# Variance offset moved off GpSimd, silu instructions placed by a rule, and new step orders in a fused conv, attention and mixture-of-experts kernel

**Profiler page.** One profiled execution on the slowest core, in us unless ns is written; L12 is line 12 of the kernel. 1 busy time (PEld: TensorE's weight loads), 2 busy tenths in 40 slices (PEclk: granted clock), 3 DMA queues, 4 the chain that ended last, 5 costly groups with the idle time before them and its releaser, 6 DMA issues.

```text
span 189.0 us, 4278 instructions
## 1 busy us (share of the span) xinstructions
PE 175.8 (93%) x1429; PEld 125.6 (66%) x1438; DVE 128.4 (68%) x452; ACT 123.4 (65%) x244; POOL 91.5 (48%) x237
## 2 busy tenths in 40 slices
PE   7999998998988968898999999999999999999994
PEld 3645555674755735886687687767768876977782
DVE  0535896678777976877798888886575676277432
ACT  2127499698998899597859869946856746101440
POOL 6493688755555755465745655175152343011000
PEclk9999999999999999999999999999999999999999
DMA  6990000000000081054000081009029180650000
GB/s 178 344 340 6 3 3 0 3 2 0 3 0 0 10 194 33 0 146 88 0 2 5 7 222 31 0 7 220 5 67 211 42 201 0 161 127 28 0 29 28
DMA packets 6933, 12.99 MB, mean 69 GB/s; under 512 B 1040, under 2 KB 5504, under 8 KB 6016
## 3 DMA queue, kind: packets, MB, share of 16 engines
q1 hardware_dynamic: 6608, 12.57, 25.2%
q10 hardware_dynamic: 304, 0.16, 0.3%
HBM read 11.44 MB, written 1.28 MB: 67 GB/s over the span
## 4 chain that ended last, share of the span: by engine, by line
PE 53%; ACT 21%; issue 7%; DVE 7%; POOL 6%; DMA 4%; SPq 1%; ACTq 0%; DVEq 0%; POOLq 0%
PE moe_ps L762 12%; PE rest_ps L779 10%; ACT EB_ L861 5%; PE rest_ps L643 5%; PE ffn_ps L694 4%; DMA WB<-w_dram 3%; ACT L875 3%; PE rest_ps L503 2%; PE rest_ps L730 2%; PE conv_ps L553 2%; PE ffn_ps L503 2%; POOL rstd L1260 2%; ACT L841 1%; PE rest_ps L666 1%; PE rest_ps L651 1%
## 5 line engine op out<-in xcount | busy, mean ns | idle before, releaser
L762 PE MATMUL moe_ps<-HWT,val_sb 128*128 128x256 f32 x128 | 32.8, 380 | 0.0
L779 PE MATMUL rest_ps<-XTT,keys_sb 128*128 128x256 f32 x112 | 30.0, 390 | 0.4 <-DVE HWT L1200 0.4
L762 PEld LDWEIGHTS moe_ps<-HWT,val_sb 128*128 128x128 f32 x128 | 23.8, 190 | 3.5 <-DVE HWT L1209 0.4
L1200 DVE SCALAR_TENSOR_TENSOR HWT<-rest_ps,WB 128x512 f32<-128x512 f32 x28 | 19.2, 685 | 9.2 <-PE rest_ps L779 5.6
L779 PEld LDWEIGHTS rest_ps<-XTT,keys_sb 128*128 128x128 f32 x112 | 19.1, 190 | 4.5 <-DVE HWT L1200 2.0
L1258 POOL TENSOR_SCALAR var<-mv 128x2 f32<-128x2 f32 x24 | 5.3, 223 | 32.8 <-DVE mv L967 32.1
L1260 POOL TENSOR_TENSOR rstd<-var,minushalf 128x2 f32<-128x2 f32 x24 | 16.9, 703 | 2.0
L861 ACT ACTIVATE EB_<-rest_ps 128x1024 f32<-128x1024 f32 x16 | 16.4, 1026 | 1.0 <-PE sc_ps L630 0.8
L861 ACT ACTIVATE EB_<-sc_ps 128x1024 f32<-128x1024 f32 x16 | 16.4, 1025 | 0.7 <-PE rest_ps L630 0.5
L643 PE MATMUL rest_ps<-EB_,PA 128*32 128x256 f32 x256 | 16.3, 384 | 0.4 <-ACT EB_ L861 0.4
L694 PE MATMUL ffn_ps<-w2T_sb,HID 128*128 128x128 f32 x128 | 16.2, 280 | 0.4 <-ACT HID L881 0.2
(11 more groups left out here) (198 smaller groups left out, 417.6 us busy)
## 6 DMA issues: line engine op xcount, KB each, us to landing
WB<-w_dram SPq DMA_DIRECT2D x28, 256.0 KB, 4.4
XT<-in_xT SPq DMA_DIRECT2D x8, 128.0 KB, 4.6
out<-OB SPq DMA_DIRECT2D x8, 128.0 KB, 2.5
X<-in_x SPq DMA_DIRECT2D x7, 128.0 KB, 4.6
keys_raw<-in_keys SPq DMA_DIRECT2D x1, 512.0 KB, 5.3
val_sb<-in_values SPq DMA_DIRECT2D x1, 512.0 KB, 6.1
pb_sb<-in_pb SPq DMA_DIRECT2D x1, 464.0 KB, 4.8
w2T_sb<-in_w2T SPq DMA_DIRECT2D x1, 256.0 KB, 4.8
```

The lines of the kernel that those rows point to most:

```text
L762: last = mm(moe_ps[:, 0:N], val_sb[:, k, :], HWT[:, k % 4, :], start=(k == 0), stop=(k == EB - 1), skip_group_check=True)
L779: last = mm(hidden_ps[0][:, i * N:(i + 1) * N], keys_sb[:, k * EPB:(k + 1) * EPB, :].rearrange("p e h -> p (e h)"), XTT[:, b % 4, :], star ...
L1200: V.scalar_tensor_tensor(out=HWT[:, half, :].rearrange("p i n -> p (i n)"), in0=hidden_ps[0][:, :], scalar=0.0, in1=WB[:, b % 2, 2 * q:2 * ...
```

**Old kernel.**

| What | Value |
|---|---|
| time, median of 3 | 190.39 us (190.13 to 192.16) |
| the profiled execution | 190.81 us, span 189.0 us |
| TensorE busy | 175.8 us (93%) |
| VectorE busy | 128.4 us (68%) |
| ScalarE busy | 123.4 us (65%) |
| GpSimd busy | 91.5 us (48%) |
| chain that ended last | PE 53%, ACT 21%, issue 7%, DVE 7%, POOL 6%, DMA 4% |
| granted TensorE clock | full in all 40 slices of the span |

**Reference program.**

```python
def conv(x):                       # per image, 256 positions
    f, g, hh = xf @ Wf + bf, xf @ Wg + bg, xf @ Wh + bh
    attn = softmax(einsum('bnd,bmd->bnm', f, g))
    return gamma * (attn @ hh) @ Wv + bv + xf

def attn(x):                       # 8 heads of 16
    c = cos(x + theta); proj = cumprod(c), with proj[0] = prod(c[1:])
    a = softmax(proj @ proj.T / 4) @ proj
    x1 = layernorm(x + a @ W_comb.T + b_comb)
    q = cos(x1[..., :8]) * cos(phi)
    return layernorm(x1 + relu(q @ W1.T + b1) @ W2.T + b2)

def moe(x):                        # 32 experts of 32 hidden units, the best two
    sel = sigmoid(x @ expert_sel.T); w = top_2(sel)
    return einsum('teh,te,ehv->tv', relu(einsum('td,edh->teh', x, keys)), w, values)

x = conv(x); t = x + attn(ln(x)); out = t + moe(ln(t))
# a layernorm divides by sqrt(var + 1e-5)
```

**Modification.** VectorE adds the offset to the variance of three norms, right behind the statistics, so that GpSimd's part of a norm is one instruction, the power. For the norm after the attention the tile Z gets a 129th column with the constant sqrt(128 * 1e-5), so that ScalarE's scaled sum of squares already holds the offset. The nine silu steps with places of their own are gone; instead a silu is issued right before a sine if an exp stands between this sine and the one before it in the order. All engines get new orders, TensorE's with 282 places for 281.

```diff
+ZEPS = math.sqrt(128 * EPS)
 ORDER = {
     "tensor": {
-        "attn_quad0": (49, 74, 106, 130, 153, 175, 198, 220),
+        "attn_quad0": (49, 74, 105, 132, 155, 177, 199, 220),
...
     "scalar": {
-        "conv_scores": (2, 4, 15, 26, 42, 67, 88, 111),
+        "conv_scores": (2, 4, 13, 24, 40, 63, 82, 103),
-        "sin_table": (5, 8, 60, 61, 74, 85, 94, 115, 167),
-        "proj_cos": (11, 20, 36, 50, 76, 95, 103, 126),
+        "proj_cos": (10, 18, 34, 48, 69, 86, 97, 119),
-        "attn_pair0": (17, 27, 45, 65, 86, 104, 123, 140),
+        "attn_pair0": (15, 25, 43, 61, 80, 98, 115, 132),
-        "attn_pair3": (22, 33, 49, 69, 91, 109, 130, 143),
+        "attn_pair3": (20, 31, 47, 66, 85, 102, 122, 135),
-        "ffn_cos": (34, 52, 71, 93, 116, 127, 147, 157),
+        "ffn_cos": (32, 49, 68, 88, 109, 117, 138, 148),
-        "moe_select": (54, 75, 96, 119, 134, 148, 158, 164),
+        "moe_select": (52, 70, 90, 111, 126, 139, 149, 156),
...
-        Z = sb("Z", [P, 2, TB, C])
-        ZQ = sb("ZQ", [P, TB, C])
+        Z = sb("Z", [P, 2, TB, C + 1])
+        ZQ = sb("ZQ", [P, TB, C + 1])
...
+            def sine_set(step, b):
+                order = ORDER["scalar"]
+                at = order[step][b]
+                sines = [p for name in ("prep_phi", "proj_cos", "ffn_cos") for p in order[name] if p < at]
+                exps = [p for name in ("conv_scores", "attn_pair0", "attn_pair1", "attn_pair2", "attn_pair3") for p in order[name] if p < at]
+                if not sines:
+                    act.wait_ge(s_ones_set, 5)
+                if not sines or max(exps, default=-1) > max(sines):
+                    fn(turned[:, len(sines):len(sines) + 1], minushalf[:, 0:1], ACT.Silu)
...
             def ffn_cos(b):
+                sine_set("ffn_cos", b)
                 act.wait_ge(s_q_frac, b + 1)
...
-                    last = fn(ZQ[:, t, :], Z[:, b % 2, t, :], ACT.Square, accum_out=zsq[:, b, t:t + 1])
+                    last = fn(ZQ[:, t, :], Z[:, b % 2, t, :], ACT.Square, scale=1.0 / math.sqrt(C), accum_out=zsq[:, b, t:t + 1])
...
                     last = V.bn_aggr(mv[:, which, b, t, :], st[:, which, b, t, :])
                 last.then_inc(mvs, 1)
+                dve.wait_ge(mvs, b + 1)
+                V.tensor_scalar(var[:, which, b, :], mv[:, which, b, :, 1], EPS, times, ALU.add, ALU.mult).then_inc(vs, 1)
...
+            G.memset(Z[:, :, :, C:C + 1], ZEPS).then_inc(s_ones_set, 1)
...
-            def rsqrt(b, which, mvs, vs, rs, times=1.0):
-                pool.wait_ge(mvs, b + 1)
-                G.tensor_scalar(var[:, which, b, :], mv[:, which, b, :, 1], EPS, times, ALU.add, ALU.mult).then_inc(vs, 1)
+            def rsqrt(b, which, vs, rs):
                 pool.wait_ge(vs, b + 1)
                 G.tensor_tensor(rstd[:, which, b, :], var[:, which, b, :], minushalf[:, :], ALU.pow).then_inc(rs, 1)
...
                 pool.wait_ge(s_z_sq, b + 1)
-                G.tensor_scalar(var[:, 1, b, :], zsq[:, b, :], 1.0 / C, EPS, ALU.mult, ALU.add).then_inc(s_z_var, 1)
-                pool.wait_ge(s_z_var, b + 1)
-                G.tensor_tensor(rstd[:, 1, b, :], var[:, 1, b, :], minushalf[:, :], ALU.pow).then_inc(s_z_rstd, 1)
+                G.tensor_tensor(rstd[:, 1, b, :], zsq[:, b, :], minushalf[:, :], ALU.pow).then_inc(s_z_rstd, 1)
```

More of the change, by code:

```diff
@@ L26 @@
     "tensor": {
[L27 to L48, removed]
[3 rows of a table removed]
-        "moe_output": (170, 200, 218, 236, 252, 261, 275),
-        "attn_quad0": (49, 74, 106, 130, 153, 175, 198, 220),
-        "attn_quad1": (61, 82, 109, 134, 156, 179, 202, 222),
-        "last_keys": (272, 274, 276, 278),
-        "last_turn": (271,),
@@ L57 @@
-        "last_spread": (273,),
-        "last_out": (277, 279, 280, 281),
-        "warm": (2, 3, 4, 5, 6, 7, 8, 9, 10, 12, 13, 15, 16, 17, 18, 20, 21, 24, 25, 28, 29, 32, 33, 34, 35, 36, 37, 45, 46, 47, 48, 50, 51, 54, 55, 56, 57, 58, 59, 63, 64, 65, 66, 67, 72, 77, 78, 79, 88, 89, 90, 91, 93, 94, 95, 99, 100, 104, 105, 112, 115, 118, 119, 124, 185, 193, 243, 244, 246, 247, 262, 263, 265, 269),
+        "conv_project": (0, 2, 31, 42, 68, 119, 146, 166),
+        "conv_stack": (11, 19, 39, 51, 83, 133, 154, 178),
@@ new lines @@
+        "conv_scores": (14, 22, 43, 69, 98, 135, 156, 180),
+        "conv_turn": (21, 33, 50, 75, 107, 137, 159, 186),
+        "prep_sel": (26,),
+        "conv_output": (25, 37, 55, 84, 109, 140, 161, 190),
+        "prep_keys": (32, 38),
+        "attn_transpose": (44, 72, 100, 129, 150, 175, 196, 212),
+        "attn_context0": (70, 85, 110, 138, 163, 183, 206, 226),
+        "attn_context1": (71, 86, 111, 142, 164, 185, 207, 227),
+        "attn_turn": (73, 92, 118, 145, 167, 188, 211, 233),
@@ new lines @@
+        "attn_back": (76, 96, 124, 149, 171, 192, 214, 237),
+        "attn_combine": (80, 101, 127, 152, 173, 194, 217, 240),
+        "prep_w1": (87,),
+        "ffn_transpose": (95, 120, 144, 168, 195, 216, 234, 252),
+        "ffn_hidden0": (97, 125, 147, 170, 197, 218, 236, 254),
+        "ffn_hidden1": (102, 128, 151, 174, 201, 221, 239, 257),
+        "ffn_output": (106, 131, 157, 182, 205, 223, 242, 259),
+        "moe_transpose": (112, 139, 162, 189, 210, 229, 247, 264),
+        "moe_select": (117, 141, 165, 193, 213, 231, 250, 267),
@@ new lines @@
+        "moe_pair0": (134, 169, 198, 215, 235, 251, 261),
+        "moe_spread": (130, 148, 184, 208, 228, 241, 256),
[3 rows of a table added]
+        "moe_output": (172, 200, 222, 238, 253, 262, 276),
+        "attn_quad0": (49, 74, 105, 132, 155, 177, 199, 220),
+        "attn_quad1": (56, 82, 108, 136, 158, 181, 203, 224),
+        "last_keys": (273, 275, 277, 279),
+        "last_turn": (272,),
+        "last_spread": (274,),
+        "last_out": (278, 280, 281, 282),
+        "warm": (1, 3, 4, 5, 6, 7, 8, 9, 10, 12, 13, 15, 16, 17, 18, 20, 23, 24, 27, 28, 29, 30, 34, 35, 36, 40, 41, 45, 46, 47, 48, 52, 53, 54, 57, 58, 59, 60, 61, 62, 63, 64, 65, 66, 67, 77, 78, 79, 81, 88, 89, 90, 91, 93, 94, 99, 103, 104, 113, 114, 115, 116, 121, 122, 123, 126, 187, 219, 245, 246, 248, 263, 265, 266, 268),
@@ L60 @@
     },
     "scalar": {
-        "conv_project": (0, 1, 6, 16, 25, 62, 82, 102),
-        "conv_scores": (2, 4, 15, 26, 42, 67, 88, 111),
-        "conv_turn": (3, 9, 19, 30, 47, 70, 89, 114),
-        "prep_sel": (10,),
-        "prep_keys": (12, 14),
-        "sin_table": (5, 8, 60, 61, 74, 85, 94, 115, 167),
-        "proj_cos": (11, 20, 36, 50, 76, 95, 103, 126),
-        "proj_split": (13, 23, 39, 56, 80, 99, 107, 129),
-        "prep_phi": (7,),
[5 rows of a table removed]
-        "attn_back": (28, 40, 57, 79, 100, 118, 136, 151),
@@ L77 @@
-        "ffn_norm": (31, 44, 64, 83, 110, 121, 138, 153),
-        "ffn_cos": (34, 52, 71, 93, 116, 127, 147, 157),
[L79 to L83, removed]
-        "moe_select": (54, 75, 96, 119, 134, 148, 158, 164),
-        "moe_spread": (63, 81, 112, 131, 144, 154, 160),
@@ L86 @@
-        "last_keys": (166, 168, 169, 170),
+        "conv_project": (0, 1, 8, 14, 23, 57, 75, 96),
+        "conv_scores": (2, 4, 13, 24, 40, 63, 82, 103),
+        "conv_turn": (3, 7, 16, 28, 45, 65, 84, 107),
+        "prep_sel": (5,),
+        "prep_keys": (9, 11),
+        "proj_cos": (10, 18, 34, 48, 69, 86, 97, 119),
+        "proj_split": (12, 21, 37, 54, 72, 92, 101, 121),
+        "prep_phi": (6,),
[5 rows of a table added]
+        "attn_back": (26, 38, 55, 76, 93, 110, 127, 143),
+        "ffn_norm": (29, 42, 60, 79, 104, 113, 130, 145),
@@ new lines @@
+        "ffn_cos": (32, 49, 68, 88, 109, 117, 138, 148),
+        "prep_w1": (35,),
+        "ffn_transpose": (36, 53, 73, 91, 112, 128, 141, 150),
+        "ffn_hidden0": (39, 56, 74, 94, 114, 129, 142, 151),
+        "ffn_hidden1": (41, 58, 78, 95, 118, 131, 144, 153),
+        "moe_transpose": (50, 67, 87, 108, 125, 137, 147, 154),
+        "moe_select": (52, 70, 90, 111, 126, 139, 149, 156),
+        "moe_spread": (59, 77, 105, 123, 136, 146, 152),
+        "last_keys": (158, 159, 160, 161),
@@ L87 @@
         "last_onehot": (155,),
-        "last_turn": (165,),
+        "last_turn": (157,),
     },
     "vector": {
[L91 to L111, removed]
[4 rows of a table removed]
-        "moe_output": (103, 129, 146, 162, 174, 181, 189, 193),
+        "conv_project": (0, 2, 9, 16, 29, 57, 79, 102),
+        "conv_stack": (3, 5, 14, 20, 39, 66, 85, 108),
+        "conv_scores": (4, 6, 17, 28, 43, 68, 87, 113),
+        "prep_phi": (1,),
@@ new lines @@
+        "conv_output": (7, 13, 24, 36, 53, 73, 94, 121),
+        "proj_norm": (8, 19, 26, 38, 55, 81, 95, 123),
+        "proj_angle": (10, 21, 33, 46, 62, 86, 99, 129),
+        "proj_reduce": (11, 22, 34, 47, 64, 88, 104, 132),
+        "proj_cos": (12, 25, 40, 54, 74, 97, 109, 133),
+        "proj_split": (15, 27, 42, 59, 77, 101, 114, 137),
+        "attn_transpose": (18, 30, 44, 63, 83, 105, 125, 144),
+        "prep_attn": (23,),
```

(58 more changed lines are left out.)

**Effect.** The edit saved 1.4% of the run time.

The changed kernel takes 188.47 us (median of 4, 187.7 to 189.1) where the kernel before takes 190.39: a ratio of 0.9864, with a 95% interval of 0.982 to 0.9907. The profiled execution took 188.75 us, with a span of 186.9 us.

A forecast was written before the change was run, and what follows sets the result against it. TensorE was taken to bound the kernel from about 80 us; loads 3.8 to 5.1 us plus variances 1.2 less 0.8 gave 4.2 to 5.5, shaded to 4.2: 186.2 us from 190.39, between 182.5 and 189.8.

The forecast's parts named there:

- The count of loads: ScalarE's order lists: about eight table loads of 1.28 us fewer in all, some 10 us of ScalarE.
- The size of that term: Table loads on the chain of waits: three or four go, worth 3.8 to 5.1 us.
- Where it comes from: Most of the 4.2 us gain arises in the first 80 us; later TensorE is nearly full.
- The term for GpSimd's variance: Norms: variances leaving GpSimd take about 1.2 us off the chain, less 0.8 us for VectorE and new waits.
- What the middle wins: Savings on the chain, mostly before 80 us: 4.2 to 5.5 us summed, 4.2 us expected in the final time.
- a risk: Full TensorE stretch: VectorE's additions and reshuffled orders delay steps, ending about 192.5 us; slower by over 1%, chance 0.07.
- The tanh's load of 1.28 us: ScalarE at 155.88 us: this load goes, since the silu's table serves the tanh too.

The follow-up runs named there:

- four buffers: The changed kernel with four output buffers in place of two; 186.52 us beside 191.10 us of the kernel before, ratio 0.9751.
- the late part of the rule alone: The kernel before, old orders, with the silu rule only for sines behind place 100 of ScalarE's order; 190.34 us beside 191.10 us, ratio 0.9931.

**Why the prediction was right in direction and too large in size.**

The forecast was 186.2 us, a gain of 4.2 us; the change gave 1.9 us by the medians (2.6 us by the ratio, 1.8 to 3.4). The main cause of the gain is the dropped table loads on ScalarE. The new rule for the silus alone, on the old orders and with the variance offset still on GpSimd, took 187.92 us where the kernel before took 191.22 beside it, a ratio of 0.982 (0.9751 to 0.989), which is 3.4 us (2.1 to 4.8). In the traces, one of each kernel, counted from the output of the first image's first norm to the last output of all, it takes 165.49 us, the kernel before 167.90 and the changed kernel 165.24: 2.41 of 2.66 us. All leads below are counted in this way.

**The count of loads was right.** The forecast counted about eight loads fewer from the order lists, some 10 us of ScalarE. The traces have 26 and 18 loads of 1.28 us each, and ScalarE is busy 123.4 and 113.2 us. It works because a table that a silu has loaded also serves the sine and the tanh in this program, while a sine without a silu got a table that made the next tanh load again. The kernel before shows both, without a silu (QC is a sine's output, SE a tanh's):

```profile
56.81 0.21 ACT L875 ACTIVATE QC<-QA 128x16 f32<-128x16 f32 x1
...
57.72 1.28 ACT L893 ACT_TABLE_LOAD   x1
59.02 0.47 ACT L893 ACTIVATE SE<-ffn_ps,rstd 128x32 f32<-128x32 f32 x2
```

and with one (turned is the silu's output, CS a sine's):

```profile
91.11 1.28 ACT L841 ACT_TABLE_LOAD   x1
92.41 0.20 ACT L841 ACTIVATE turned<-minushalf 128x1 f32<-128x1 f32 x1
92.52 0.40 ACT L847 ACTIVATE CS<-ARG 128x256 f32<-128x256 f32 x1
92.82 0.45 ACT L893 ACTIVATE SE<-ffn_ps,rstd 128x32 f32<-128x32 f32 x2
```

With a silu's load ahead of every group of sines no tanh has a load, 0 against 3. That exp and tanh share a set, so that a tanh behind an exp needs no load, is stated by the Trainium skill, page "ScalarE: Activation LUTs", section "Table sets: the hidden batching unit"; the trace agrees: in the kernel before the tanh at 128.16 us follows the exps at 121.33 and 122.55 us without a load between.

**The size of that term was too high by the traces.** The forecast took 3.8 to 5.1 us for three or four loads that leave the chain, and carried them to the end. The rule alone brought 2.41 us (3.4 us by the times, whose interval leaves both open). By its trace the four loads that it drops before 100 us are worth about what the forecast said: from the second to the fifth image's attention sum its lead goes from -1.12 to 2.70 us. What the sum lacks is that the rule also moves the first load: behind a copy for which ScalarE waits, and no longer ahead of it. The kernel with the rule alone is 1.01 us behind at the first image's sum. And behind the fifth image's sum its lead no longer grows, though four more loads are dropped there: it is 2.60 us at the seventh image's sum and 2.41 us at the end.

**Where it comes from was right in part.** The forecast put most of it before 80 us, since TensorE was busy only 25.09 of 30 us between 50 and 80 us. That became 28.30 us, 0.9 us of the difference in matmuls whose results nobody reads. The lead of the changed kernel is 2.07 us at the fourth image's attention sum (about 78 us), 3.53 at the fifth's (about 95 us) and 4.43 at the seventh's (about 127 us), so half of it arose behind 80 us, where the forecast saw little to win. Dropping only the four loads behind 100 us gave a ratio of 0.9931 (0.9892 to 0.997), against 0.982 for all eight, and about 0.4 us in the trace.

**The term for GpSimd's variance did not hold by itself.** The forecast took 1.2 us off the chain for it, less 0.8 us for VectorE. With the old orders the offset brought nothing by itself (191.84 us beside 191.22, ratio 1.0015, 0.997 to 1.0061), and added to the rule it gave 0.23 us in the traces, with no gain in the times (0.9851 against 0.982, intervals that overlap). GpSimd did get 6.3 us of its busy time back, but it had stood idle for VectorE's statistics 32.1 us in all ahead of this step before, and in the changed kernel it stands idle 33.1 us there. VectorE paid 203 ns for each of the 24 additions, where 160 ns were assumed. With the new orders, though, the offset counts: moved back to GpSimd it costs 2.02 us in the traces.

**What the middle wins was carried to the end.** This is the step that failed. The forecast treated the new orders only as a risk, by which the reshuffling would delay steps ahead of TensorE in the full stretch, and gave them no term in the sum; and it let what is saved on the chain arrive at the end in full. In sum the orders bring nothing: the same change with the old orders takes 165.26 us from the first norm's output to the last output, with the new orders 165.24, and the times agree (ratios 0.9851 and 0.9864 to the kernel before). But this nothing is a gain and a loss. By the seventh image's attention sum the changed kernel leads by 4.43 us, where the old orders give 2.63; so the forecast's 4.2 us are there at that point, but 1.8 of them come from a term that the forecast did not have, which is luck. At the last output 2.66 us are left, while the old orders keep their 2.64. The traces place a part of the loss. VectorE stands still for 3.40 us until the first image's store frees an output buffer; with four buffers the seventh image reached its expert stage 0.72 us sooner, and the last output came 0.35 us sooner. And the seventh image needs 6.82 us from there to its weights, not 5.83 us, since TensorE's order puts a pair of an earlier image ahead of its selection, and VectorE's order a product and an output ahead of its weights. From these weights to the last output every kernel takes 27.0 to 27.4 us, so what is late there ends late. The tanh's load of 1.28 us, which the forecast saw leave the chain in this very stretch, and the sine's load ahead of it save 0.44 us there with the old orders; the new orders give that back and more.

**What stays open.** With rule and new orders, but the offset on GpSimd, the time is that of the kernel before (ratio 0.9998, 0.9957 to 1.0039), and 0.64 us of lead are left in the trace. So the offset matters to these orders though hardly to the old ones. Which step it holds up was not isolated, nor was the selection's place in TensorE's order tried alone.

**What to carry to other kernels.**

Count the switches of function tables in the order in which an engine issues its work, and find out which set serves several functions of the loop: one load at the head of a group is cheap when no other function changes it back, and it costs least ahead of a wait: behind one it cost 1.0 us here. Work taken from an engine that mostly waits for its input gave next to nothing here with the old order (0.23 us) and 2.0 us with an order built on it, so a new order is a term of the sum of its own, to be tried with the old one. And before counting a gain in the middle of a kernel, look for the last milestone behind which all versions take the same time; only what arrives sooner there counts.

**What the runs showed of the hardware that was not expected.**

TensorE's granted clock falls in some executions of four of the eight kernels: the three that keep the early loads, and the one with rule and new orders but the offset on GpSimd. With the late part of the rule alone, in stretches of 2 us (the columns of a stretch as before; the granted clock is the third number from the end):

```profile
66.00:68.00 2.00, 1.48 (x13) 0.97 (x10) 1.58 (x5) 1.99 (x2) 1.11 (x3) 1.00 0.06 16
68.00:70.00 2.00, 0.92 (x18) 0.49 (x18) 1.49 (x7) 1.92 (x5) 1.83 (x4) 1.00 1.12 291
70.00:72.00 2.00, 1.55 (x18) 0.83 (x22) 1.53 (x8) 2.00 (x3) 0.46 (x2) 0.83 0.99 217
72.00:74.00 2.00, 2.00 (x24) 0.85 (x16) 0.58 (x3) 1.83 (x3) 0.86 (x3) 0.50 0.14 29
74.00:76.00 2.00, 2.00 (x18) 1.72 (x15) 0.53 (x2) 1.02 (x3) 1.56 (x5) 0.82 0.00 0
```

TensorE was busy 0.92 of 2 us, and then its clock was at the lower level, 1.2 GHz, for all of 72 to 74 us. From the third to the fourth image's Z this execution took 18.42 us and that of the kernel before, at full clock, 17.19. A mean clock of 0.989 to 0.991 over the run stands in 17 of 40 executions of the kernel before, in 6 of 12 with the late part of the rule, in 7 of 12 with the offset alone and in 10 of 12 with rule, new orders and the offset on GpSimd; in none of the 22 of the four others. The profile of the kernel before is one without such a fall, and the gain of the rule is seen in the traces without it, so this is at most an addition and not the cause.

The start of a run has two speeds. The four matmuls of the first projection, in order of time on TensorE in the changed kernel:

```profile
5.17 1.40 PE L552 MATMUL conv_ps<-pa_sb,XT 128*128 128x160 f32 x4
```

and in the kernel with rule and offset on the old orders:

```profile
5.17 0.78 PE L552 MATMUL conv_ps<-pa_sb,XT 128*128 128x160 f32 x4 [0.26 <-DVE pa_sb L1002]
```

The granted clock reads 1.00 in both between 4 and 6 us, but the trace has no record of it there: the first one, a full clock, stands at 10.36 us after the span's start in the first and at 4.63 us in the second. In the eight traces this first record comes at 9.05 to 10.36 us in six, and ScalarE's first exp then starts at 12.24 to 12.89 us, the later the record the later the exp. It comes at 4.63 and 3.96 us in the two others (rule and offset on the old orders, and four output buffers), whose first exp starts at 10.63 and 10.38 us. The first Y of VectorE follows 6.2 to 6.3 us behind that exp in all eight, at 19.11 us in the changed kernel and at 16.85 us in the one with the old orders. So the times of one kernel hold starts that differ by some 2 us, and the milestones were counted from Y.
